# First-layer attention: probabilities transposed and weighed in three pieces of up to 128 columns in place of four heads of 77

### What is the reference?

```python
q = (query @ Wq + bq).reshape(B, Sq, H, D)
k = (key @ Wk + bk).reshape(B, Sk, H, D)
v = (value @ Wv + bv).reshape(B, Sk, H, D)
scores = jnp.einsum('bqhd,bkhd->bhqk', q, k) * scale
scores = jnp.where(mask, jnp.float32(-1000000000.0), scores)
probs = jax.nn.softmax(scores, axis=-1)
ctx = jnp.einsum('bhqk,bkhd->bqhd', probs, v).reshape(B, Sq, H * D)
return ctx @ Wo + bo
```

### What was edited?

The 308 columns are cut at 128 and 256, whatever the head, so there are three pieces (128, 128 and 52 columns) and three products. The rows of the values in Vd follow the pieces: a head that lies across a border is loaded in two transfers, which makes 6 pieces for each part (high, low) in place of 4. The PT tiles and their banks alternate over the groups (turn), since three is odd.

```diff
@@ -231,7 +231,10 @@
     KT = -(-BK // P)
     FULL = (KT - 1) * P
     LAST = BK - FULL
-    VW = HC * P - (P - HD)
+    KEYS = HC * SK
+    NK = -(-KEYS // P)
+    ROWS = [min(P, KEYS - k * P) for k in range(NK)]
+    VW = NK * P
     OS = C + 1
 
     with ExitStack() as ctx:
@@ -339,12 +342,15 @@
         group = lambda s: 0 <= s < G
         batch = lambda b: 0 <= b < B
         tiles_of = lambda k: LAST if k == KT - 1 else P
+        edges = sorted({n * SK for n in range(HC + 1)} | {k * P for k in range(NK)})
+        pieces = [(e // P, e % P, e // SK, e % SK, e1 - e) for e, e1 in zip(edges, edges[1:])]
+        turn = lambda s, n: (NK * s + n) % 2
 
 
         reader = {"S": dve_s, "Q": dve_s, "PT": dve_s, "O": dve_s, "xT": dve_s, "fT": dve_s, "Wo": dve_s, "h": act_s,
                   "L": dve_s, "aT": act_s, "si": act_s, "cT": dve_s, "K": dve_s, "V": dve_s, "gh": act_s}
         bank_of, users = {}, [None] * 8
-        place = {"gh": lambda n: 3 + n % 2, "S": lambda s, t: (4 * s + t) % 3, "PT": lambda s, n: 3 + n % 2, "O": lambda s: 5, "Q": lambda s: 6,
+        place = {"gh": lambda n: 3 + n % 2, "S": lambda s, t: (4 * s + t) % 3, "PT": lambda s, n: 3 + turn(s, n), "O": lambda s: 5, "Q": lambda s: 6,
                  "Wo": lambda b, t: 7 - t % 2, "xT": lambda b, c: (0, 1, 2, 7)[c], "fT": lambda b, c: (0, 1, 2, 7)[c],
                  "h": lambda b, j: 7 - j, "L": lambda b: 0, "aT": lambda b: 7, "si": lambda b: 6,
                  "cT": lambda c: c, "K": lambda m, half: (5 + 2 * m + half) % 6, "V": lambda k: (k + 1) % 6}
@@ -385,10 +391,10 @@
             def values(s):
                 b, c = divmod(s, C)
                 for z in range(2):
-                    for n in range(HC):
-                        d = c * P + n * HD
-                        sp.dma_start(f32(Vd[z][0:SK, c, n * P:n * P + HD]),
-                                     V_s[z][b * SK:(b + 1) * SK, d:d + HD]).then_inc(vd_in[c], 16)
+                    for k, r0, n, s0, r in pieces:
+                        d = n * HD
+                        sp.dma_start(f32(Vd[z][r0:r0 + r, c, k * P + d:k * P + d + HD]),
+                                     V_s[z][b * SK + s0:b * SK + s0 + r, c * P + d:c * P + d + HD]).then_inc(vd_in[c], 16)
 
             for m in range(2):
                 sp.wait_ge(k_out[m], 16 * C)
@@ -418,13 +424,13 @@
                     sp.wait_ge(*pe_s.after("xT", B - 1, C - 1))
                     hidden_weights(0)
                 if s == G:
-                    sp.wait_ge(*pe_s.after("PT", G - 1, HC - 1))
+                    sp.wait_ge(*pe_s.after("PT", G - 1, NK - 1))
                     hidden_weights(1)
                 if s == G + 1:
                     sp.wait_ge(*pe_s.after("gh", 0))
                     hidden_weights(2)
                 if group(s - 1) and group(s - 1 + C):
-                    sp.wait_ge(*pe_s.after("PV", s - 1, HC - 1))
+                    sp.wait_ge(*pe_s.after("PV", s - 1, NK - 1))
                     values(s - 1 + C)
                 if c == 1:
                     if batch(b + 1) and batch(b + 2):
@@ -608,18 +614,18 @@
                 if n == 0:
                     pe.wait_ge(*pool_s.after("probs", s))
                 for t in range(NT):
-                    m = pe.transpose(ps[0:SK, t * P:(t + 1) * P], E[s % 2][:, t, n, :], ident[:, :])
+                    m = pe.transpose(ps[0:ROWS[n], t * P:(t + 1) * P], both[:, s % 2, t * KEYS + n * P:t * KEYS + n * P + ROWS[n]], ident[:, :])
                 m.then_inc(*pe_s.mark("PT", s, n))
 
             def read_out(s, n):
                 b, c = divmod(s, C)
                 if n == 0:
                     claim(pe, "O", s)
-                    pe.wait_ge(vd_in[c], 16 * 2 * HC * (b + 1))
+                    pe.wait_ge(vd_in[c], 16 * 2 * len(pieces) * (b + 1))
                 pe.wait_ge(*dve_s.after("free", "PT", s, n))
-                w = n * (P - HD)
-                product(pe, bank_of["O", s][:, :], [z[:, c, w:w + P] for z in Vd], [z[:, :] for z in PT[n % 2]],
-                        n == 0, n == HC - 1).then_inc(*pe_s.mark("PV", s, n))
+                r = ROWS[n]
+                product(pe, bank_of["O", s][:, :], [z[0:r, c, n * P:(n + 1) * P] for z in Vd], [z[0:r, :] for z in PT[turn(s, n)]],
+                        n == 0, n == NK - 1).then_inc(*pe_s.mark("PV", s, n))
 
             def weights_and_sums(b):
                 ps = claim(pe, "aT", b)
@@ -655,9 +661,9 @@
                 if group(s + 2):
                     queries(s + 2)
                 if group(s):
-                    for n in range(2):
-                        read_out(s, n)
-                        probabilities(s, n + 2)
+                    read_out(s, 0)
+                    probabilities(s, 2)
+                    read_out(s, 1)
                 if c == 0:
                     if batch(b - 1):
                         output(b - 1, 0)
@@ -687,7 +693,7 @@
                         project(ps[0:r, :], part(cT, lambda z, j: z[j][k == KT - 1][:, k * P % FULL:k * P % FULL + r]),
                                 part(Wv, lambda z, j: z[:, j, :])).then_inc(*pe_s.mark("V", k))
                 if group(s):
-                    for n in range(2, HC):
+                    for n in range(2, NK):
                         read_out(s, n)
 
         @block.scalar
@@ -712,7 +718,7 @@
                     act.activation(Kz[m % 2][0][:, cols], Kf[half], ACT.Copy).then_inc(*act_s.mark("hi", "K", m, half))
             w_scalar(act, 2, 3)
             def probabilities_hi(s, n):
-                hi_of(PT[n % 2][0][0:SK, :], bank_of["PT", s, n][0:SK, :], "PT", s, n)
+                hi_of(PT[turn(s, n)][0][0:ROWS[n], :], bank_of["PT", s, n][0:ROWS[n], :], "PT", s, n)
 
             for s in steps:
                 b, c = divmod(s, C)
@@ -722,7 +728,7 @@
                     act.activation(gh[n], bank_of["gh", n][:, 0:C * NS], ACT.Copy).then_inc(*act_s.mark("free", "gh", n))
                 if group(s - 1):
                     d = (s - 1) % C
-                    act.wait_ge(*pe_s.after("PV", s - 1, HC - 1))
+                    act.wait_ge(*pe_s.after("PV", s - 1, NK - 1))
                     act.activation(oT[0][:, (s - 1) % OS, :], bank_of["O", s - 1][:, :], ACT.Identity,
                                    bias=bv[:, d:d + 1]).then_inc(*act_s.mark("hi", "O", s - 1))
                 if s == 0:
@@ -749,8 +755,8 @@
                     act.wait_ge(*dve_s.after("free", "S", s + 1, NT - 1))
                     act.activation(both[:, e, :], both[:, e, :], ACT.Exp, scale=SCALE).then_inc(*act_s.mark("exp", s + 1))
                 if group(s):
-                    probabilities_hi(s, 2)
-                    probabilities_hi(s, 3)
+                    for n in range(2, NK):
+                        probabilities_hi(s, n)
                 if c == 1 and batch(b + 1):
                     for k in range(C):
                         hi_of(xT[0][:, k, :], bank_of["xT", b + 1, k][:, :], "xT", b + 1, k)
@@ -851,7 +857,8 @@
                 mask_row(b)
             w_vector(dve, 2, 3)
             def probabilities_lo(s, n):
-                lo_of(PT[n % 2][1][0:SK, :], bank_of["PT", s, n][0:SK, :], PT[n % 2][0][0:SK, :], "PT", s, n)
+                r, i = ROWS[n], turn(s, n)
+                lo_of(PT[i][1][0:r, :], bank_of["PT", s, n][0:r, :], PT[i][0][0:r, :], "PT", s, n)
 
             def read_out_lo(s):
                 d = s % C
@@ -908,8 +915,8 @@
                     dve.wait_ge(*dve_s.after("sum", s + 1))
                     dve.reciprocal(sums, sums).then_inc(*dve_s.mark("rsum", s + 1))
                 if group(s):
-                    probabilities_lo(s, 2)
-                    probabilities_lo(s, 3)
+                    for n in range(2, NK):
+                        probabilities_lo(s, n)
                 if c == 0 and batch(b - 2):
                     for j in range(J):
                         dve.wait_ge(*act_s.after("hhi", b - 2, j))
```

### What does the profiler show before the change?

The page is one execution under the profiler, slowest core; times in us unless marked ns, Lnnn a source line. Parts: engine busy times, 40 slices in busy tenths (PEclk is TensorE's granted clock), DMA queues, the critical chain, the costliest instruction groups (busy, mean ns, idle before and its releaser), DMA issues. The chain is left out here.

```text
span 2929.5 us, 41389 instructions
## 1 busy us (share of the span) xinstructions
PE 2664.5 (91%) x14790; PEld 2217.7 (76%) x14790; DVE 2036.7 (70%) x4037; ACT 1532.9 (52%) x2929; POOL 1522.8 (52%) x1149
## 2 busy tenths in 40 slices
PE   6799999986778699999999999999999999799698
PEld 5687887863435588888888888888888887677476
DVE  3677777742546377777777777777777777577656
ACT  2344344421213377777777777777777777111175
POOL 2355544320000166666666666666666666465555
PEclk9899999997888799999999999999999999899899
DMA  5222222123348633334333243332433314668475
GB/s 186 57 54 56 56 56 57 41 95 128 115 154 316 226 79 81 109 76 121 78 79 110 76 121 78 79 110 75 121 78 79 108 51 135 207 240 282 158 277 186
DMA packets 211758, 351.15 MB, mean 120 GB/s; under 512 B 75071, under 2 KB 81602, under 8 KB 203863
## 3 DMA queue, kind: packets, MB, share of 16 engines
q1 hardware_dynamic: 192771, 284.88, 32.7%
q0 software_dynamic: 11680, 45.02, 4.1%
q10 hardware_dynamic: 7104, 18.61, 1.6%
HBM read 172.47 MB, written 156.64 MB: 112 GB/s over the span
## 5 line engine op out<-in xcount | busy, mean ns | idle before, releaser
L1873 POOL TENSOR_SCALAR pa_Pr<-pa_Pr,pa_rs 128x590 f32<-128x590 f32 x512 | 902.0, 1768 | 487.7 <-DVE pa_rs L2102 487.5
L2106 DVE TENSOR_REDUCE pa_least<-pa_S 128x1 f32<-128x590 f32 x512 | 390.4, 762 | 230.6 <-PE pa_S L1937 228.5
L2027 ACT ACTIVATE pa_Pr<-pa_S,pa_least 128x590 f32<-128x590 f32 x512 | 385.0, 752 | 99.4 <-DVE pa_least L2106 96.2
L2059 DVE TENSOR_TENSOR pa_PTl<-pa_W,pa_PTh 128x512 fp32r<-128x512 f32 (+1 forms) x640 | 420.9, 683 | 20.3 <-ACT pa_PTh L1998 16.0
L1998 ACT ACTIVATE pa_PTh<-pa_W 128x512 fp32r<-128x512 f32 (+1 forms) x640 | 366.6, 595 | 59.2 <-PE pa_W L1948 47.6
L1948 PE MATMUL pa_W<-pa_ident,pa_Pr 128*128 128x128 f32 (+1 forms) x2560 | 370.8, 276 | 0.6
L1948 PEld LDWEIGHTS pa_W<-pa_ident,pa_Pr 128*128 128x128 f32 (+1 forms) x2560 | 303.3, 142 | 30.5 <-POOL pa_Pr L1873 2.9
L1964 PE MATMUL pa_O<-pa_PTh,pa_V 128*128 128x512 f32 (+1 forms) x640 | 289.5, 452 | 17.1 <-DVE pa_PTl L2059 12.8
L1965 PE MATMUL pa_O<-pa_PTl,pa_V 128*128 128x512 f32 (+1 forms) x640 | 253.2, 396 | 0.0
L1935 PE MATMUL pa_S<-pa_U,pa_Qh 128*128 128x296 f32 (+1 forms) x1024 | 228.8, 305 | 7.4 <-ACT pa_Pr L2027 0.4
L1935 PEld LDWEIGHTS pa_S<-pa_U,pa_Qh 128*128 128x128 f32 x1024 | 183.2, 188 | 55.4 <-ACT pa_Pr L2027 21.2
(11 more groups left out here) (503 smaller groups left out, 6647.5 us busy)
## 6 DMA issues: line engine op xcount, KB each, us to landing
xs_s<-pa_Ql SPq DMA_DIRECT2D x57, 576.0 KB
pa_Um<-pa_U SPq DMA_DIRECT2D x128, 147.5 KB
pa_Qh<-pa_Qh SPq DMA_DIRECT2D x128, 128.0 KB
o_s<-pa_O_hi SPq DMA_DIRECT2D x64, 256.0 KB, 2.0
o_s<-pa_O_lo SPq DMA_DIRECT2D x64, 256.0 KB, 2.3
Wkv_hi<-o_s SPq DMA_DIRECT2D x8, 2048.0 KB, 11.2
Wkv_lo<-o_s SPq DMA_DIRECT2D x8, 2048.0 KB, 16.7
l_xa<-x SPq DMA_DIRECT2D x8, 1024.0 KB, 6.4
```

Source lines behind the costliest of these rows:

```text
L1873: pool.tensor_scalar(p, p, rs[:, g % 2, t:t + 1], None, ALU.mult).then_inc(*pool_s.mark("probs", n))
L2027: act.activation(Pr[g % 2][:, t, :], scored[n % 2], ACT.Exp, scale=-1.0, bias=least[:, g % 2, t:t + 1], accum_out=rs[:, g % 2, t:t + 1]).t ...
L2059: dve.tensor_tensor(out, src, f32(hi_ap), ALU.subtract).then_inc(*dve_s.mark(*name))
L2106: dve.tensor_reduce(least[:, g % 2, t:t + 1], scored[n % 2], AX, ALU.min).then_inc(*dve_s.mark("least", n))
```

### How fast was the old version?

| | before |
| --- | --- |
| time, median of 3 runs | 2927.92 us (2922.82 to 2928.58) |
| profiled execution, its own time | 2931.27 us |
| its span | 2929.5 us |
| its mean granted TensorE clock | 0.957 |
| 60 to 100 us: TensorE, VectorE, ScalarE, GpSimd busy; clock | 24.47, 18.95, 9.01, 4.32 us of 40; 0.86 |
| 220 to 300 us: the same | 77.50, 63.93, 31.01, 39.59 us of 80; 1.00 |
| 460 to 540 us: the same | 77.27, 61.00, 32.48, 44.78 us of 80; 0.98 |

### What was expected?

The prediction took TensorE to bound the first layer's attention groups: 39 us of work gone, less 5 and 5 us of waits and 6 us at the start, makes 23 us, so 2905 us, range 2893 to 2917.

### Faster or slower?

The kernel needs nearly the same time, 0.21% less.

The changed kernel took 2923.95 us (median of 20 runs, 2918.99 to 2932.83), the kernel before 2931.57 us on the same chips (20 runs, 2922.82 to 2940.15): ratio 0.9979, 95% interval 0.9971 to 0.9988. So it is faster, by 0.2% or about 6 to 8 us, where 23 us were forecast and 2893 to 2917 us was the range.

What follows compares the result with a forecast made beforehand.

Steps and rivals of the forecast that it cites:

- TensorE is the bound: First layer's attention, 32 groups: TensorE busy 77.5 of the 80 us from 220 to 300, at clock 1.00.
- The work that is gone: Per group four transposes (0.52 us) and one product of three matmuls (0.70): 1.2 us, times 32, 39 us at most.
- The other pieces cost the same with 128 rows as with 77, since the time follows the columns streamed: Remaining pieces of each group: row count was taken not to change their time, so no cost was put down.
- the sum: Whole kernel: 39 us gained, less 5 and 5 for waits and 6 at the start, gives 23 us.
- The waits, 10 us: Groups: 5 us become longer waits for VectorE's shifted scores, some 5 more at other softmax ends and GpSimd's normalisation.
- The start, 6 us: Four groups' queued values: 16 transfers more at 0.39 us delay the next batch's x, once, in full.
- The way to slower: Longer value queues delay keys and x, TensorE waits some 5 us in each of 8 batches: about 2945 us; slower 0.04.

### Why was the prediction right in its direction and wrong in its size?

**The main cause.** The change is faster because TensorE bounds the first layer's 32 groups and 128 transposes and 32 products are gone. It is faster by only a third of the forecast because its third product has 52 rows and because TensorE's clock fell more often, which cost 8.5 us more in the traces. With that product alone put on 128 rows, the kernel took 2916.3 us, ratio 0.9951 in place of 0.9979: 8 us of the 16 that were missing. In the traces of these two kernels the groups differ by 7.2 us: TensorE needs 8.4 us less outside its waits, 4.6 us of that only make its waits longer, and the clock costs 3.4 us less. So of the two causes the run shows the rows alone; that they also act through the clock rests on the traces and on the clocks of the runs.

**TensorE is the bound, right.** It is busy 76.9 of 80 us in the changed kernel from 220 to 300 us. The work that is gone was put at 1.2 us a group, 39 us. By the starts of the matmuls it is 1.1 us, 36 us: the product 0.70, four transposes with what they cost the matmul behind them 0.43.

**"The other pieces cost the same with 128 rows as with 77, since the time follows the columns streamed": this is the step that failed.** For the two pieces of 128 rows it held; in the kernel before too the products ran on all 128 rows, 77 of them in use. The third piece has 52, the only new row count, and the step did not look at it. Where a 52-row matmul stands between 128-row ones, the sequence is 0.32 to 0.40 us longer than with full rows: behind the router's matmuls for example 0.20 in place of 0.11 us ahead of it, 0.32 in place of 0.23 behind it, and 0.25 in place of 0.14 to the next but one. With the products of the kernel before on 77 rows in place of 128, the distances stayed as they were. The Trainium skill, page "TensorEngine Tiling (Array Packing)", section "Key Properties", says that changing the tiling mode drains TensorE. The longer distances at 52 rows would fit that, and at 77 rows there is no such cost; in which mode a matmul ran, no trace here shows.

**The clock was left out of the sum.** Over its 20 runs the changed kernel's mean granted clock was 0.9516; over 15 runs of the kernel before, taken beside the later kernels, it was 0.9567. In the changed kernel's 20 runs the time falls by 1.9 us for each 0.001 of clock (a line fitted through them), so 0.005 stands for some 10 us. In the traces it is five falls more to 0.50 (1.2 GHz of 2.4), 1.7 us each, 8.5 us. Two things went with more falls. One is fewer rows: with the products of the kernel before put on 77 rows and the distances of the matmuls unchanged, the clock was 0.9528 beside 0.9576 and the kernel 13 us slower (ratio 1.0045); and with the changed kernel's third product on 128 rows the clock was 0.9544. Why fewer rows should lower the clock stays open. The other is waits, and here the evidence is thinner. With seven spare matmuls in the 2 us waits for VectorE, on top of the 128 rows and of an earlier x, the low stretches between 110 and 610 us went from six to two and the ratio from 0.9927 to 0.9904, though the intervals of the two ratios overlap. The same spare matmuls with 52 rows still there gave 0.9962 in place of 0.9979 and a clock of 0.9542; the one trace of that kernel, its slowest run, has its falls in other places at the same cost. The page "TensorE: Matmul & The Clock Gate" of the Trainium skill, section "What's actually happening", has the same two levels, 1.2 GHz and 2.4 GHz; the traces agree, 0.50 and 1.00.

**The waits, 10 us.** In the third group of a batch (the prediction called it the second) TensorE waited 1.8 to 2.0 us for the shifted scores, and 1.8 to 2.5 after: in the view of waits all waits for them in the groups sum to 11.0 us before and 13.4 after, 2.4 more and not 5. The transposes' wait for GpSimd's normalisation went from 2.6 to 3.5 us, and 1.5 us of short waits for VectorE are new. What was not named is the first batch: TensorE waits in its groups for the cut probabilities, three times 1.9 us and then 2.4, 1.7 more in all. From the first to the third of them both kernels took 37 us, so three groups, 3.3 us of the gain, won nothing; one fall of the clock more stands there too. All waits together grew by 6.6 us, where 10 were put down.

**The start, 6 us.** Right in kind: the 16 transfers more put off the second batch's x. VectorE's idle time for it grew from 5.75 to 10.16 us and the first product came 4.0 us later, so the term was 4 and not 6. With x queued ahead of three of the four groups' values the kernel took 2912.0 us, 9 us less than the changed kernel by the ratios, and in its trace the first product came 12.1 us earlier and the last 13.0. So the wait, old and new, was on the path.

**The way to slower,** a later x and later keys in each batch, did not happen: TensorE never waited for keys, and GpSimd's waits for x were 23.3 us in all, 23.7 before.

**The sum again.** Of the 23 us of the forecast, 3 were not there because the work that is gone was 36 us and not 39. Of these 36 us, 10 came back in longer distances between the matmuls (TensorE's time at full clock and without waits fell by 26.1 us); 8.4 of the 10 go away with the third product on 128 rows, and under 2 are not assigned. The clock took 8.5. Two terms were put too high and hid 5 us of the miss: the waits grew by 6.6 and not 10, and the start lost 4 and not 6. That leaves 7 us, and by the traces the changed kernel is 6.9 us ahead at the last product. The span was 9.7 us shorter; the layers behind the groups, the same in all these kernels, took 2305 to 2319 us from trace to trace.

### What carries over to other kernels?

When pieces are made fewer and larger, look at the short one that is left over: where tiles hold zeros beyond the data, give the product its full 128 rows: that alone gave 8 us here. Before a loop's transfers are cut finer, see what stands behind them in the same queue at the start. And a gain summed up at full clock is an upper bound where the clock can fall more often: read the clock in windows of 1 or 2 us, since a mean of 0.97 hid nine falls to 0.50 here.

### What did the runs show that I had not expected?

- The number of rows is not free. 52 rows cost 0.32 to 0.40 us at the borders to 128-row matmuls; 77 rows cost nothing there.
- With 77 rows in place of 128 in 384 of the matmuls, at the same columns and distances, the mean clock went from 0.9576 to 0.9528 and the time up by 13 us. The kernel's distances alone would have said that nothing had changed.
- Falls came also with no wait ahead of them, behind 64-column matmuls and a 52-row product (at 297 and 502 us in the changed kernel); in the same places the kernel before had none. Falls are not fixed to a place: the executions have them in different batches, and each kernel has one trace, so a count of falls is that of one execution.
